# A three-layer graph attention kernel: table setup and first node projections put into one phase

## What was changed

`setup` and `nodes_in` become one phase, `start`. TensorE goes through the 25 pairs of node tiles and does the matmuls and transposes of the tables between them, at fixed pairs. ScalarE does all evictions of the pairs and issues the stores of `htab` from its own queue. VectorE builds `wx` of the first layer early, the other weights between the steps of the tables. Node features are loaded into the space of the accumulator `acc`, so `acc` is cleared at the start of the first `edges` phase, by VectorE in place of GpSimd. The table of ends is read back ahead of the `link` stores. The 13 `link` stores are no longer awaited at the end of the phase; the first layer waits for the first of them before its first `link` load, and for the other 12 at macro 8. The tables for window indices are computed for every second column alone.

```diff
+ORDERS_AT, COLUMNS_AT, SEL_AT, TURN_AT = 2, 4, 8, 16
...
-            phase(setup, A, m, d, psum)
-            phase(nodes_in, A, m, d, psum)
+            phase(start, A, m, d, psum)
...
                 sp.dma_start(firsts[:, :], ...).then_inc(first_in, 16)
+                load_w(0, "L0_gnn_W1").then_inc(w0_in, 16)
+                for i in range(2):
+                    load_att(i).then_inc(w0_in, 16)
+                for c in range(CHUNKS):
+                    load_x(c)
+                # the other weights and small loads follow (w_in)
...
-                sp.wait_ge(rows_ready, 3)
+                sp.wait_ge(ends_out, 16 * 5)
+                for i, (r, at) in enumerate(((0, 1), (0, 2), (1, 0), (1, 1), (2, 1))):
+                    sp.dma_start(fr[:, i, :], d["ends"]...).then_inc(ends_back, 16)
+                sp.wait_ge(link_ready, 1)
                 for c in range(NC):
+                    if c == 4:
+                        sp.wait_ge(tab_ready, 1)
+                        sp.dma_start(d["tab"], tab[:, :]).then_inc(tab_out, 16)
                     sp.dma_start(d["link"][c * P:(c + 1) * P, :, :],
-                                 link[:, c, :]...).then_inc(link_out, 16)
-                sp.wait_ge(rows_out, 16 * 6)
-                for i, (row, at) in enumerate(((0, 1), (0, 2), (1, 0), (1, 1), (2, 1))):
-                    sp.dma_start(fr[:, i, :], d["ends"]...).then_inc(ends_back, 16)
-                sp.wait_ge(tab_ready, 1)
-                sp.dma_start(d["tab"], tab[:, :]).then_inc(tab_out, 16)
+                                 link[:, c, :]...).then_inc(link_out[min(c, 1)], 16)
                 sp.wait_ge(tab_out, 16)
-                sp.wait_ge(link_out, 16 * NC)
+                sp.wait_ge(nd_out, 16)
                 sp.wait_ge(w_in, 16 * WL)
...
-                pool.memset(m["acc"][:, :, :], 0.0).then_inc(const, 1)
...
                 V.tensor_copy(row_i[:, :], row_f[:, :]).then_inc(idx_ready, 1)
+                dve.wait_ge(w0_in, 16 * 3)
+                weights(0)
+                dve.sem_inc(w0_ready, 1)
...
                 dve.sem_inc(to_pe, 1)
+                dve.wait_ge(w_in, 16 * WL)
+                weights(1)
                 dve.wait_ge(ps_done, 2)
-                then(V.tensor_scalar(idx[:, :], psum[:, 0, NC:2 * NC], ...))
+                then(V.tensor_scalar(idx[:, :], psI[:, NC:2 * NC], ...))
                 dve.sem_inc(idx_ready, 1)
...
                     X.activation(row[:, i % 2, :, :], psum[:, 2:4, 0:ROW], ACT.Copy).then_inc(row_ready, 1)
+                    X.activation(a_dst[:, 2 * i:2 * i + 2, :], psum[:, 2:4, ROW:ROW + H], ACT.Copy
+                                 ).then_inc(adst_ready, 1)
...
+                    act.wait_ge(row_ready, i + 1)
+                    act.dma_start(load_pair(d["htab"][0], i), row[:, i % 2, :, :]).then_inc(row_out[i % 2], 16)
...
+                pe.wait_ge(const, 1)
+                pe.wait_ge(w0_ready, 1)
+                for i in range(PAIRS):
+                    nodes(i)
+                    if i == ORDERS_AT:
+                        orders()
+                    if i == COLUMNS_AT:
+                        columns()
+                        step_tables()
+                    if i == SEL_AT:
+                        selector()
+                    if i == TURN_AT:
+                        turn_ends()
+                    if TURN_AT <= i < TURN_AT + GROUPS:
+                        turn_group(i - TURN_AT)
+                    if i == TURN_AT + GROUPS:
+                        bias_rows()
...
 # edges, SyncE
+                    if l == 0 and M == 0:
+                        sp.wait_ge(m["link_out"][0], 16)
+                    if l == 0 and M == P // G:
+                        sp.wait_ge(m["link_out"][1], 16 * (NC - 1))
                     sp.dma_start(link[:, b, :], d["link"][M * G:(M + 1) * G, :, :]...)
...
 # edges, VectorE
+                if l == 0:
+                    ch.inc(V.memset(m["acc"][:, :, :], 0.0))
```

More of the change, by code:

```diff
@@ L129, in build @@
         psum = ctx.enter_context(nc.psum_tensor("psum", [P, 8, 512], F32))
+        m["link_out"] = [nc.alloc_semaphore(name=f"link_out{i}") for i in range(2)]
         with ExitStack() as early:
@@ L135, in build @@
             m["wx"] = [sb_early(f"wx{l}", [P, KT, ROW + H]) for l in range(3)]
+            m["link"] = sb_early("link", [P, NC, P + 1])
             m["wres"] = sb_early("wres", [P, KT, F])
@@ L144, in build, with load_pair, start @@
         phase(edges, A, m, d, psum, 2, out)
[L147 to L152, removed]
+def load_pair(dram, i):
+    return dram[i * 2 * P:(i + 1) * 2 * P, :].rearrange("(b p) c -> p b c", p=P)
+def start(nc, sem, A, m, d, psum):
+    chunk_in = [sem(f"x_in{c}") for c in range(CHUNKS)]
+    row_out = [sem(f"row_out{b}_s") for b in range(2)]
+    (w0_in, w_in, first_in, const, thr_ready, row_in, to_pe, ps_done, idx_ready, recs_in, ends_ready, ends_out, nd_ready,
+     nd_out, link_ready, ends_back, tab_ready, tab_out, tr_ready, tr_done, tr_used, w0_ready, w_ready, sel_ready, dv,
+     pool_own) = (
+        sem(k + "_s") for k in ("w0_in", "w_in", "first_in", "const", "thr_ready", "row_in", "to_pe", "ps_done",
+                                "idx_ready", "recs_in", "ends_ready", "ends_out", "nd_ready", "nd_out", "link_ready",
+                                "ends_back", "tab_ready", "tab_out", "tr_ready", "tr_done", "tr_used", "w0_ready",
+                                "w_ready", "sel_ready", "dve", "pool"))
+    (act_ready, h_tr, h_t_ready, proj, row_ready, adst_ready) = (
+        sem(k + "_s") for k in ("act_ready", "h_tr", "h_t_ready", "proj", "row_ready", "adst_ready"))
     W = WINDOWS
+    per = PAIRS // CHUNKS
+    link_out = m["link_out"]
     with ExitStack() as ctx:
@@ L156, in sb @@
             return ctx.enter_context(nc.sbuf_tensor(name + "_s", shape, dt))
+        x_all = m["acc"][:, :, :].rearrange("p t c -> p (t c)")[:, 0:TILES * F].rearrange("p (t c) -> p t c", c=F)
+        h_in = sb("h_in", [P, 2, F])
+        h_t = sb("h_t", [P, 2, KT, P])
+        row = sb("row", [P, 2, 2, ROW])
+        a_dst = sb("a_dst", [P, TILES, H])
         w_raw = sb("w_raw", [P, 3, KT, F])
@@ L199, in setup @@
         ne = sb("ne", [P, NC, P])
-        link = sb("link", [P, NC, P + 1])
+        link = m["link"]
         srcf = sb("srcf", [P, NC, P])
@@ L209, in setup @@
         pads = sb("pads", [1, 1])
-        WL = 3 + 8 + 2 * (G // 2) + 1 + 1 + 1 + 5 + 3 + 4
+        WL = 2 + 6 + 2 * (G // 2) + 1 + 1 + 1 + 5 + 3 + 4
         GROUPS = -(-NC // 4)
+        psI = psum[:, 4, :]
+        cuts = [(0, min(512, STEPS)), (min(512, STEPS), STEPS)]
         with nc.Block() as block:
@@ L215, in _, with load_att, load_w, load_x @@
             def _(sp):
-                sp.dma_start(firsts[:, :], A["first_dst"][0:BLOCKS].partition_broadcast(W)).then_inc(first_in, 16)
-                for l, w in enumerate(("L0_gnn_W1", "L0_gnn_W2", "L1_gnn_W")):
-                    sp.dma_start(w_raw[:, l, :, :], A[w].rearrange("(k p) c -> p k c", p=P)).then_inc(w_in, 16)
                 atts = ("L0_gnn_att_src1", "L0_gnn_att_dst1", "L0_gnn_att_src2", "L0_gnn_att_dst2",
                         "L1_gnn_att_src", "L1_gnn_att_dst", "L0_gnn_att_e1", "L0_gnn_att_e2")
-                for i, a in enumerate(atts):
-                    sp.dma_start(att[:, i, :], A[a].rearrange("h c -> (h c)").partition_broadcast(P)
-                                 ).then_inc(w_in, 16)
+                def load_att(i):
+                    return sp.dma_start(att[:, i, :], A[atts[i]].rearrange("h c -> (h c)").partition_broadcast(P))
+                def load_w(l, w):
+                    return sp.dma_start(w_raw[:, l, :, :], A[w].rearrange("(k p) c -> p k c", p=P))
+                def load_x(c):
+                    n = TILES // CHUNKS
+                    sp.dma_start(x_all[:, c * n:(c + 1) * n, :],
+                                 A["x"][c * n * P:(c + 1) * n * P, :].rearrange("(t p) c -> p t c", p=P)
+                                 ).then_inc(chunk_in[c], 16)
+                sp.dma_start(firsts[:, :], A["first_dst"][0:BLOCKS].partition_broadcast(W)).then_inc(first_in, 16)
+                load_w(0, "L0_gnn_W1").then_inc(w0_in, 16)
[3 more added lines that the diff above has]
+                    load_x(c)
+                for l, w in ((1, "L0_gnn_W2"), (2, "L1_gnn_W")):
+                    load_w(l, w).then_inc(w_in, 16)
+                for i in range(2, 8):
+                    load_att(i).then_inc(w_in, 16)
                 for l, w in enumerate(("L0_gnn_W_e1", "L0_gnn_W_e2")):
@@ L246, in _ @@
-                sp.wait_ge(rows_ready, 2)
-                sp.dma_start(d["nd"].rearrange("(c p) e -> p c e", p=P), nd16[:, :, :]).then_inc(rows_out, 16)
-                sp.wait_ge(rows_ready, 3)
+                                 ends_t[a * NC:(a + 1) * NC, :]).then_inc(ends_out, 16)
+                sp.dma_start(d["ends"][1:2, 0:1], pads[:, :]).then_inc(ends_out, 16)
```

(161 more changed lines are left out.)

174 lines of the change are left out of this document (11 added, 163 removed).

## The computation

```python
def gat_conv(x, src, dst, edge_attr, W, att_src, att_dst, W_e, att_e, bias):
    xp = (x @ W).reshape(-1, H, C)
    a_src = einsum('nhc,hc->nh', xp, att_src)
    a_dst = einsum('nhc,hc->nh', xp, att_dst)
    a_edge = edge_attr @ einsum('dhc,hc->dh', W_e, att_e)
    alpha = leaky_relu(a_src[src] + a_dst[dst] + a_edge, 0.2)
    ex = exp(alpha - segment_max(alpha, dst)[dst])
    alpha = ex / (segment_sum(ex, dst)[dst] + 1e-16)
    return segment_sum(xp[src] * alpha[:, :, None], dst) + bias

h = gat_conv(relu(x), ..., W1)
h = gat_conv(relu(h), ..., W2)
x = layernorm(x + (h + x))
# third convolution without edge features, with self loops and a residual
# product, then layernorm, feed-forward (256 -> 1024 -> 256), sums, layernorm
```

## The kernel as it stood

| | before |
|---|---|
| time, median of 3 runs | 6778.78 us |
| the profiled execution | 6780.28 us |
| its span in the trace | 6778.6 us |
| TensorE busy | 5200.4 us (77%) |
| VectorE busy | 4344.0 us (64%) |
| ScalarE busy | 4149.9 us (61%) |
| GpSimd busy | 4774.5 us (70%) |
| mean granted TensorE clock, share of full speed | 0.823 |
| first load of the first `edges` phase is issued at | 251.93 us |

### One profiled run, no edit

How to read it: one execution, slowest core, us unless ns; L and a number is a source line. 1 busy time by engine, 2 the same in 40 slices (tenths; PEclk the granted TensorE clock), 3 DMA queues, 4 the chain that set the end, 5 groups by cost and what they waited for, 6 DMA issues and landing times. The chain is left out here.

```text
span 6778.6 us, 133209 instructions
## 1 busy us (share of the span) xinstructions
PE 5200.4 (77%) x31697; PEld 3849.3 (57%) x31697; DVE 4344.0 (64%) x11843; ACT 4149.9 (61%) x8211; POOL 4774.5 (70%) x5033
## 2 busy tenths in 40 slices
PE   2677777777777768787878788868888888888887
PEld 1455555555555545555555555645666666666665
DVE  3266666666666656666666666656676767666665
ACT  0556555555555456666666666656676666676675
POOL 1377777777777577777777777757777777777773
PEclk7888888888888878888888888777888888888888
DMA  6455555555555455555555555545555545555553
GB/s 99 132 148 148 150 148 149 149 147 151 147 151 147 116 152 156 158 157 158 158 157 158 157 158 155 160 124 144 142 147 145 140 143 144 143 141 144 142 148 84
DMA packets 514261, 982.42 MB, mean 145 GB/s; under 512 B 133351, under 2 KB 313105, under 8 KB 513534
## 3 DMA queue, kind: packets, MB, share of 16 engines
q0 software_dynamic: 240336, 676.91, 37.2%
q1 hardware_dynamic: 273198, 296.98, 14.8%
HBM read 926.23 MB, written 47.15 MB: 144 GB/s over the span
## 5 line engine op out<-in xcount | busy, mean ns | idle before, releaser
L833 POOL DMA_INDIRECT gbuf_e<-htab,src_t x4992 | 4741.6, 950 | 1889.4 <-issue 1505.0
L1074 PE MATMUL psum<-gbuf_e,onehot_e 128*128 128x264 f32 (+1 forms) x9984 | 3130.8, 461 | 83.0 <-DVE gbuf_e L1269 82.2
L1074 PEld LDWEIGHTS psum<-gbuf_e,onehot_e 128*128 128x128 f32 x9984 | 2165.5, 228 | 539.3 <-issue 90.7
L1269 DVE TENSOR_TENSOR gbuf_e<-gbuf_e,psum 128x1024 f32<-128x1024 f32 x1248 | 1494.3, 1215 | 210.3 <-ACT psum L873 195.9
L848 ACT ACTIVATE onehot_e<-iota,nd_t 128x128 f32<-128x128 f32 x4992 | 1496.2, 388 | 70.8 <-PE psum L1074 70.5
L1280 DVE TENSOR_TENSOR acc<-acc,psum 128x264 f32 (+1 forms) x2496 | 1062.9, 426 | 672.0 <-PE psum L1074 598.9
L1061 PE MATMUL psum<-a_dst,onehot_t_e 128*128 x14976 | 789.9, 170 | 81.9 <-issue 53.9
L1080 PE MATMUL psum<-ident,alpha_e 128*128 128x128 f32 x312 | 125.9, 403 | 915.2 <-DVE alpha_e L1299 912.1
L1061 PEld LDWEIGHTS psum<-a_dst,onehot_t_e 128*128 128x128 bf16 x14976 | 701.1, 100 | 213.2 <-issue 110.7
L863 ACT ACTIVATE onehot_t_e<-dl_e,pidx 128x2048 bf16<-128x2048 bf16 x312 | 621.4, 1992 | 242.1 <-DMA dl_e<-nd_dram 242.1
L873 ACT ACTIVATE psum<-dif_e 128x128 f32<-128x128 f32 x312 | 87.4, 280 | 1038.4 <-DVE dif_e L1344 999.6
(11 more groups left out here) (250 smaller groups left out, 4895.2 us busy)
## 6 DMA issues: line engine op xcount, KB each, us to landing
dl_e<-nd_dram SPq DMA_DIRECT2D x312, 512.0 KB
gbuf_e<-htab,src_t POOLq DMA_INDIRECT x4992
ea_e<-in_ea_b SPq DMA_DIRECT2D x1664, 16.0 KB
link_e<-link_dram SPq DMA_DIRECT2D x312, 64.5 KB
htab<-row_e SPq DMA_DIRECT2D x98, 132.0 KB
link_dram<-link_s SPq DMA_DIRECT2D x13, 516.0 KB, 17.4
htab<-row_n SPq DMA_DIRECT2D x25, 264.0 KB
own_row_e<-htab SPq DMA_DIRECT2D x49, 132.0 KB
```

The source lines that it names most:

```text
L833: pool.indirect_dma_start(out=gbuf[:, M % SLOTS, t, 0:ROW], out_offset=None, in_=d["htab"][l], in_offset=bass.IndirectOffsetOnAxis(ap=m["s ...
L1074: last = X.matmul(psM[:, step % banks, 0:W], onehot[:, M % 2, t + j, :], gbuf[:, M % SLOTS, t + j, :], start=j == 0, stop=j == J - 1)
L1269: V.tensor_tensor(rows, rows, exP[:, t, :].unsqueeze(3).to_broadcast([P, 4, H, C]), ALU.mult).then_inc(weighted, 1)
```

## Forecast, written ahead of the run

The stage chain ahead of the layers was to shrink until SyncE's link stores end it near 162 us, 90 us earlier; 4 us go to delayed first loads: 6778.8 - 90 + 4 = 6693 us, between 6668 and 6718 us.

## On the chip

New time over old: 0.9852, so faster.

The kernel after the change takes 6676.56 us (median of 4 runs, 6674.01 to 6682.07) against 6777.62 us before. The ratio is 0.9852, with a 95% interval of 0.9838 to 0.9866: 101 us, or 1.5%, faster. The profiled execution took 6674.01 us, its span is 6672.3 us, and the mean granted TensorE clock is 0.824 (before 0.823).

What follows compares the result with a forecast made beforehand.

Steps and rivals of the forecast that it cites:

- the stretch ahead of the layers: Before the first edges load at 251.93 us: the change is worth what it takes from these 252 us, 90 us.
- Its rival: Layers: mean TensorE clock 0.01 under 0.823 costs some 80 us; with 20 us of stalled stores, about 6790 us; slower: 0.01.
- the pairs start near 15 us: First phase: after the change the 25 pairs of node tiles should start near 15 us.
- the clearing of acc free: First edges phase, VectorE: 50 memsets of 0.28 us, 14 us, fit into its 21.99 us wait for the first gather.
- the start of the link stores: Merged phase, SyncE's queue: the link stores start near 108 us, after the ends' way out and back.
- The 4 us charged below: Start of the layer: link stores still under way delay its first loads by perhaps 4 us.
- The ends were to be turned near 95 us: Merged phase: the ends are turned only after pair 16, near 95 us.
- Their way to DRAM and back: Merged phase, between the turn of the ends and the link stores: some 13 us.
- who ends the phase: End of the merged phase: SyncE, not TensorE, ends it, near 162 us, 90 us earlier.
- 10 us for sharing the DMA engines: Link stores: beyond their 44.46 us, sharing the DMA engines with the last htab stores adds about 10 us.
- 4 us each and 25 us of table work: Pairs: 3.2 us each growing to about 4, so 100 us, plus about 25 us for TensorE's table work in between.
- near 145 us: Merged phase: the pairs end near 145 us.

## Review

### Why the prediction was right in kind and too small in size

**The main cause.** The change wins because stages that ran one after the other on different engines now run at once; the layers behind them are untouched. The first load of the first layer moved from 251.93 to 146.92 us, 105.0 us earlier, and the stretch behind it stayed at 6526.7 and 6525.4 us. Two overlaps were taken away, one after the other. With TensorE's table work put ahead of the 25 node pairs the load came at 200.50 us, so that overlap is worth 53.6 us. With the pairs also held until the link stores had landed it came at 227.39 us: 26.9 us for running them under those stores. Each against the kernel before run beside it, the gains in time are 101.1, 43.2 and 14.3 us, so these two steps are 57.9 and 28.8 us.

The rest, 24.5 us by the place of the load and 14.3 us by the time (7 to 20 us by its interval), was not taken apart in the merged kernel. That it is the order of the stores, with the small read of the ends no longer behind the link stores, is argued from a likeness: the kernel before with that order, and with the wait for the link stores moved into the first layer, gained 27.3 us by the place and 24.5 us by the time (6750.62 us). The early loads of x and the clearing of acc moved from GpSimd to VectorE were not tried alone.

**What held.** The prediction took the gain from the stretch ahead of the layers alone. Its rival, a lower mean clock in the layers that costs 80 us, did not come: the granted clock was 0.823 before and 0.824 after. It let the pairs start near 15 us; the first matmul is at 13.5 us. It called the clearing of acc free, 14 us inside a wait of 22 us for the first gather; the first logits came 22.4 us behind the first load, before 22.6 us.

**What was mis-sized: the start of the link stores.** The prediction put it near 108 us; it was 92.99 us, and these 15 us are most of the miss between 6693 and 6676.6 us. (The 4 us charged below and 1.2 us of the time taken for the kernel before add to it, and the medians moved 4 us less than the load did.) Two terms made it up. The ends were to be turned near 95 us, from 4 us a pair plus table work; a pair took 3.69 us, and the ends were copied out of PSUM at 87.26 us. Their way to DRAM and back was then charged with 13 us, which is what the read took from issue to use before (120.26 to 133.18 us). But the link stores need not wait for the data to come back, only for the five reads to be issued: the first link store was issued 92.99 - 87.57 = 5.4 us after the first store of the ends.

**What failed: who ends the phase.** The prediction said SyncE's link stores would, 54 us after the first of them, from 44.46 us of stores and 10 us for sharing the DMA engines with the last htab stores. The 44.46 us were the time from first to last issue, not of the transfers: in the kernel after the last link store landed 16.0 us behind its issue. The phase did end 53.9 us after the first link store, but the agreement is luck in part. SyncE had issued the last one after 47.5 us and then waited 5.0 us for another engine; by the trace that was ScalarE, still awaiting its last htab store, issued at 134.71 us. Under the link stores the pairs had lost 17.5 us in three waits for their own stores, which the sum had left out, and TensorE ran at the lower clock behind such waits. It came out even because the pairs had been given 4 us each and 25 us of table work, and needed less: with the link stores held back until they were done, the last pair was evicted at 122.44 us, not near 145 us. With the turn of the ends moved behind pair 20 the link stores began 19.4 us later, yet the phase ended only 7.1 us later, with SyncE last this time. The end is thus set by whichever of two streams is last. That the link stores slow the pairs is shown, but not by a steady amount: ScalarE lost 17.5 us to its own stores under them, 8.1 us in another kernel that differs only in a later wait, and nothing to them where the link stores were held back. That the pairs slow the link stores is less sure: these took 47.5 and 41.9 us from first to last issue in those two kernels and 37.9 us when held back, but 44.5 us in the kernel before, also with no htab store beside them. The Trainium skill, "DMA: Bandwidth & Descriptors", section "Issuing engines are not separate DMA queues", says that DMAs from different engines end up on the same 16 DMA engines and interleave there. This trace agrees: moving the htab stores to ScalarE's queue did not keep them clear of SyncE's.

**What mattered little.** The prediction charged 4 us for link stores still under way when the layer begins. The last of them did land 6.7 us behind the first load of the layer, and that load landed later (the ScalarE step that needs it started 8.1 us behind the issue, before 3.9 us), but the wait for the first gather covered it. Awaiting all link stores at the end of the merged phase gave 6678.63 us, no difference from 6676.56 us that can be told, although SyncE waited 10.6 us for them in the traced execution: there the last store of either stream was issued over 4 us earlier than in the kernel after. So the deferred wait, which looks like a main point of the change, is worth between nothing and some 8 us in it, the latter estimated from the landing near 153.6 us. Whether it is worth more in a phase that ends sooner was not tried.

### What to carry to other kernels

When a prologue is a chain of stages on different engines with barriers between them, look for the place where the next big stage begins, and price a merge by how far that place can move; all that lies behind it stays as it was. Read the order of one queue for loads that stand behind long stores they do not depend on: putting a small read ahead of 44 us of stores, and awaiting those stores later, gave the kernel before a gain a quarter as large as that of the whole change, at the cost of a few lines. When two streams of transfers are made to overlap, count what they take from each other (here 8.1 to 17.5 us of waits for the pairs) before deciding which of them ends the stage. And do not read a place in one traced execution as the price of a wait: look at what was waited for, and how long.

### What the runs showed of the hardware that was not expected

VectorE's first steps on the records did not end before GpSimd had cleared acc in the kernel before. The timeline of before, and behind it the same steps in the kernel after, where GpSimd clears nothing:

```profile
57.15 11.45 POOL L316 MEMSET acc<- 128x13600 f32 x1
...
59.12 9.52 DVE L393 CAST srcf_s<-recs_s 128x1664 f32<-128x1664 int32 x1
60.92 7.72 DVE L394 TENSOR_TENSOR ne_s<-recs_s 128x1664 f32<-128x1664 int32 x1
...
73.42 1.01 DVE L402 CAST nd_s<-nd_s 128x1664 bf16<-128x1664 f32 x1
```

```profile
69.03 1.88 DVE L450 CAST srcf_s<-recs_s 128x1664 f32<-128x1664 int32 x1
70.83 1.88 DVE L451 TENSOR_TENSOR ne_s<-recs_s 128x1664 f32<-128x1664 int32 x1
```

The cast of 1664 elements took 9.52 us, ending at 68.64 us, just when the clearing ended (68.60 us); alone it took 1.88 us. The Trainium skill, "SBUF — State Buffer", section "Who interferes with whom", says that casts can enter a mode in which VectorE and GpSimd lock each other out of a shared port pair for a whole instruction. The rows look like such a lock, and the kernel before with its stores reordered shows them again (a cast of 9.48 us). But whether it is that mode stays open: alone this cast took 1.88 us, as long as the tensor_tensor of the same size behind it, which was held to 68.64 us as well, while another cast of 1664 elements took 1.01 us. No run varied this alone. It lay on the way to the link stores, but moving the clearing to VectorE shows no gain there, because in the kernel after the records arrived 9.9 us later (first cast at 68.87 us, before 58.96 us).

A stall of the stores costs the pairs twice, once in the wait and once in TensorE's clock. TensorE's rows of the kernel after: the eight projection matmuls behind a wait of almost 5 us took 4.00 us, the next eight, behind one of 1.06 us, 2.10 us.

```profile
123.33 4.00 PE L554 MATMUL psum<-wx,h_t_s 128*128 128x272 f32 x8 [4.84 <-ACT h_t_s L518]
...
128.91 2.10 PE L554 MATMUL psum<-wx,h_t_s 128*128 128x272 f32 x8 [1.06 <-ACT h_t_s L518]
```

The table of windows shows it in the granted clock (stretch and length in us, then busy us of PE, PEld, DVE, ACT and POOL with their instructions, granted clock, DMA share, GB/s). From 50 to 93 us the clock is 1.00, the level of 2.4 GHz, and the mean under the link stores is 0.79. The last two rows are the stretches of the two groups of matmuls: 0.50, the level of 1.2 GHz, then 1.00 again.

```profile
50.00:93.00 43.00, 31.59 (x164) 24.47 (x162) 20.83 (x38) 21.34 (x59) 12.49 (x13) 1.00 0.42 121
93.00:147.00 54.00, 24.42 (x104) 17.45 (x103) 9.02 (x27) 12.41 (x34) 0.00 (x0) 0.79 1.21 163
...
123.00:127.40 4.40, 4.07 (x10) 3.03 (x11) 0.00 (x0) 1.11 (x4) 0.00 (x0) 0.50 1.24 172
128.80:131.00 2.20, 2.09 (x8) 1.44 (x8) 0.00 (x0) 0.33 (x2) 0.00 (x0) 1.00 1.21 170
```

The row of VectorE's clearing of acc shows 11.39 us from 149.82 us, yet the phase began at 146.92 us and the row says that nothing released it ("issue"). From the first load to the next memset it is 161.22 - 146.92 = 14.3 us, and 14.3 us again in the kernel with the link stores awaited (161.94 - 147.64 us). That is 50 times the 0.28 us of the 272-element memset, so the row of so long an instruction seems to begin late; that it does is a reading of these rows, not something that a run tested.
